# Mixture-of-experts tiles with the first-layer weights stationary instead of the input tile

## The diff under test

The first product has its operands exchanged: 128-column blocks of the first weights are stationary and the transposed input moves, so the hidden tile comes out of TensorE already transposed. Its copy by VectorE and the four transposes fall away with their signals. ScalarE copies the 128 x 512 first weights of each tile's expert from `W1E` into one of two fixed slots, two tiles ahead, and loads the expert number for it into a register. VectorE adds the bias straight from the product's PSUM bank. The pipeline is one step shorter between the first and the second product.

```diff
--- before.py
+++ after.py
@@ -117,6 +117,7 @@
         tile_in = ROOM[:, 0:GN].rearrange("p (c d) -> p c d", d=D)
         tile_out = ROOM[:, GN:2 * GN].rearrange("p (c d) -> p c d", d=D)
         tile_inT = ROOM[:, 3 * GN:3 * GN + 2 * P].rearrange("p (c n) -> p c n", c=2)
+        w1_slot = (ROOM[:, 4 * GN:5 * GN], ROOM[:, 7 * GN:8 * GN])
         B1E = sb("B1E", [P, NE, FC])
         ident_rw = sb("ident_rw", [P, P + NE])
         ident = ident_rw[:, 0:P]; rw = ident_rw[:, P:P + NE]
@@ -164,7 +165,7 @@
         base = sb("base", [P, NE]); regi = sb("regi", [P, NE], I32); regf = sb("regf", [P, NE])
         pads = sb("pads", [P, NE], I32); tiles = sb("tiles", [P, NE]); ends = sb("ends", [P, NE]); jump = sb("jump", [P, NE])
         seqi = sb("seqi", [P, LIST], I32); seq = sb("seq", [P, LIST])
-        row_at = sb("row_at", [P, LIST], I32); expert_at = sb("expert_at", [P, LIST], I32); pair_at = sb("pair_at", [P, LIST + 3], I32); eight_at = sb("eight_at", [P, (LIST - 3) // 4], I32)
+        row_at = sb("row_at", [P, LIST], I32); expert_at = sb("expert_at", [P, LIST + 1], I32); pair_at = sb("pair_at", [P, LIST + 3], I32); eight_at = sb("eight_at", [P, (LIST - 3) // 4], I32)
         st = sb("st", [P, GT, 6]); mv = sb("mv", [P, GT, 2]); ve = sb("ve", [P, GT]); rstd = sb("rstd", [P, GT])
         xn = sb("xn", [P, GT, D]); xn2 = part(GT * D).rearrange("p (t d) -> p t d", d=D)
         st2, st3 = (sb(f"st{k}", [P, GT, 6]) for k in (2, 3))
@@ -215,8 +216,8 @@
         gate_act = sem("gate_act"); gate_dve = sem("gate_dve")
 
         tile_ld = [sem(f"tile_ld{c}") for c in range(4)]; tile_st = [sem(f"tile_st{c}") for c in range(4)]
-        e_T, e_in, e_h, e_hc, e_hT, e_add, e_relu, e_y, e_yc = (
-            signal(n, lead=2) for n in ("e_T", "e_in", "e_h", "e_hc", "e_hT", "e_add", "e_relu", "e_y", "e_yc"))
+        e_w, e_T, e_in, e_h, e_add, e_relu, e_y, e_yc = (
+            signal(n, lead=2) for n in ("e_w", "e_T", "e_in", "e_h", "e_add", "e_relu", "e_y", "e_yc"))
 
         y_ld = [signal(f"y_ld{c}", 16 * 2 * GT) for c in range(2)]; y_mul = signal("y_mul", 2); y_add = signal("y_add")
         r_mul = signal("r_mul"); r_swp = signal("r_swp"); r_x = signal("r_x")
@@ -288,16 +289,16 @@
         def tile_pipeline(eng, step):
 
 
-            step(Place(-1, 1), True, False, False, False)
-            step(Place(-1, 2), True, True, False, False)
-            step(Place(-1, 3), True, True, True, False)
+            step(Place(-1, 0), True, False, False, False)
+            step(Place(-1, 1), True, True, False, False)
+            step(Place(-1, 2), True, True, True, False)
+            step(Place(-1, 3), True, True, True, True)
             with eng.Fori(0, (LIST - 3) // 4) as j:
                 for q in range(4):
                     step(Place(j, q), True, True, True, True)
             j = (LIST - 3) // 4
-            step(Place(j, 0), False, True, True, True)
-            step(Place(j, 1), False, False, True, True)
-            step(Place(j, 2), False, False, False, True)
+            step(Place(j, 0), False, False, True, True)
+            step(Place(j, 1), False, False, False, True)
 
         block = ctx.enter_context(nc.Block())
 
@@ -684,7 +685,7 @@
                 n[0] += 1
                 ins.then_inc(act_set, 1)
 
-            for sig in (a_row, e_in, e_relu):
+            for sig in (a_row, e_w, e_in, e_relu):
                 sig.open(act)
             act.wait_ge(ld_first, 16 * N_FIRST)
             def deviation(g):
@@ -754,15 +755,23 @@
             act.wait_ge(gate_dve, 1)
             act.activation(g2, m2[:, :], ACT.Exp).then_inc(gate_act, 1)
 
-            def step(place, ahead, first, middle, last):
+            act.wait_ge(paired, 1)
+            act.wait_ge(ld_exp, 32)
+            act.wait_ge(pe_set, E_CT)
+
+            def step(place, staged, ahead, middle, last):
                 if ahead:
                     hold(act, e_T, place.at(1))
                     hold(act, e_h, place.at(-1))
                     act.activation(tile_inT[:, place.slot(1) % 2, :], PS[:, 2 + place.slot(1) % 2, 0:P], ACT.Copy).then_inc(e_in.sem, 1)
                 if middle:
-                    hold(act, e_add, place.at(-1))
-                    hd = hid[:, 0, 2 + place.slot(-1) % 2, :]
+                    hold(act, e_add, place.at(0))
+                    hd = hid[:, 0, 2 + place.slot(0) % 2, :]
                     act.activation(hd, hd, ACT.Relu).then_inc(e_relu.sem, 1)
+                if staged:
+                    expert = act.value_load(expert_at[0:1, bass.ds(place.at(2), 1)], min_val=0, max_val=NE - 1)
+                    hold(act, e_h, place.at(0))
+                    act.activation(w1_slot[place.slot(2) % 2], W1E[:, bass.ds(expert, 1), :].rearrange("p o f -> p (o f)"), ACT.Copy).then_inc(e_w.sem, 1)
             tile_pipeline(act, step)
             act.wait_ge(vb_ones, 2)
 
@@ -902,7 +911,7 @@
                 ins.then_inc(dve_set, 1)
                 dve.wait_ge(dve_set, n[0])
 
-            for sig in (placed, e_hc, e_add, e_yc):
+            for sig in (placed, e_add, e_yc):
                 sig.open(dve)
             for done in tile_st:
                 dve.sem_inc(done, 16)
@@ -1087,10 +1096,11 @@
             assert n[0] == D_WUS, n[0]
 
             then(dve.tensor_scalar(listf, listf, float(NE - 1), None, ALU.min))
-            then(dve.tensor_copy(expert_at[:, :], listf))
+            then(dve.memset(expert_at[:, LIST:LIST + 1], 0))
+            then(dve.tensor_copy(expert_at[:, 0:LIST], listf))
             then(dve.memset(pairf, 0.0))
             then(dve.tensor_scalar(pairf[:, 0:LIST], listf, float(NE), None, ALU.mult))
-            then(dve.tensor_tensor(pairf[:, 3:LIST + 3], pairf[:, 3:LIST + 3], listf, ALU.add))
+            then(dve.tensor_tensor(pairf[:, 2:LIST + 2], pairf[:, 2:LIST + 2], listf, ALU.add))
             then(dve.tensor_copy(pair_at[:, :], pairf))
             quad = pairf[:, 3:LIST].rearrange("p (j q) -> p j q", q=4)
             for q in range(1, 4):
@@ -1127,24 +1137,19 @@
             assert n[0] == D_WIDX, n[0]
             dve.wait_ge(ld_exp_b, 32)
 
-            def step(place, ahead, first, middle, last):
-                if first:
+            def step(place, staged, ahead, middle, last):
+                if middle:
                     c = place.slot(0) % 2
+                    expert = dve.value_load(expert_at[0:1, bass.ds(place.at(0), 1)], min_val=0, max_val=NE - 1)
                     hold(dve, e_h, place.at(0))
-                    hold(dve, e_hT, place.at(-2))
-                    dve.tensor_copy(hid[:, 0, c, :], W[c][:, :]).then_inc(e_hc.sem, 1)
-                if middle:
-                    c = place.slot(-1) % 2
-                    expert = dve.value_load(expert_at[0:1, bass.ds(place.at(-1), 1)], min_val=0, max_val=NE - 1)
-                    hold(dve, e_hT, place.at(-1))
-                    hold_apart(dve, e_y, place.at(-3))
+                    hold_apart(dve, e_y, place.at(-2))
                     dve.tensor_tensor(hid[:, 0, 2 + c, :].rearrange("p (c n) -> p c n", c=FC), PS[:, c, :].rearrange("p (c n) -> p c n", c=FC),
                                       bc(B1E[:, bass.ds(expert, 1), :].rearrange("p o c -> p (o c)"), P), ALU.add).then_inc(e_add.sem, 1)
                 if last:
-                    c = place.slot(-2)
-                    expert = dve.value_load(expert_at[0:1, bass.ds(place.at(-2), 1)], min_val=0, max_val=NE - 1)
-                    hold(dve, e_y, place.at(-2))
-                    dve.wait_ge(tile_st[c], place.round(-2) * 16 + 16)
+                    c = place.slot(-1)
+                    expert = dve.value_load(expert_at[0:1, bass.ds(place.at(-1), 1)], min_val=0, max_val=NE - 1)
+                    hold(dve, e_y, place.at(-1))
+                    dve.wait_ge(tile_st[c], place.round(-1) * 16 + 16)
                     dve.sem_inc(passed["DVE"])
                     dve.tensor_tensor(tile_out[:, c, :], W[2 + c % 2][:, 0:P], B2E[:, bass.ds(expert, 1), :].rearrange("p o d -> p (o d)"), ALU.add).then_inc(e_yc.sem, 1)
 
@@ -1352,7 +1357,7 @@
                 ins.then_inc(pe_set, 1)
                 assert n[0] == at, (n[0], at)
 
-            for sig in (a_T, a_rT, e_T, e_h, e_hT, e_y):
+            for sig in (a_T, a_rT, e_T, e_h, e_y):
                 sig.open(pe)
             pe.wait_ge(ld_first, 16 * N_FIRST)
             pe.wait_ge(pool_set, P_SET)
@@ -1430,43 +1435,38 @@
             pe.wait_ge(ld_exp, 32)
             eight = [None]
 
-            def step(place, ahead, first, middle, last):
-
-                if isinstance(place.j, int):
-                    two = pe.value_load(pair_at[0:1, place.at(1):place.at(2)], min_val=0, max_val=NE * NE - 1)
-                else:
-                    if place.q == 0:
-                        eight[0] = pe.value_load(eight_at[0:1, bass.ds(place.j, 1)], min_val=0, max_val=NE ** 8 - 1)
-                    two = eight[0] // NE ** (2 * place.q) % (NE * NE)
```

(33 more changed lines are left out.)

## The program it belongs to

```python
probs = jax.nn.softmax(h_flat @ router_w, axis=-1)
gates, idx = jax.lax.top_k(probs, 2)
gates = gates / gates.sum(-1, keepdims=True)
combine = zeros((N, 8)).at[arange(N)[:, None], idx].add(gates)
hid  = relu(einsum('nd,edf->nef', h_flat, exp_w1) + exp_b1)   # d = 128, f = 512
eout = einsum('nef,efd->ned', hid, exp_w2) + exp_b2
y    = einsum('ned,ne->nd', eout, combine)
```

## The kernel as it stood

| what | value |
|---|---|
| median of 3 runs | 596.73 us (596.25 to 597.32) |
| the profiled execution | 596.48 us, span 594.7 us |
| PE busy | 445.8 us (75%) |
| DVE busy | 415.5 us (70%) |
| ACT busy | 261.7 us (44%) |
| POOL busy | 325.8 us (55%) |
| granted TensorE clock, mean | 0.961 |
| PE busy from 180 to 300 us | 118.7 of 120 us, granted clock 1.00 |

### One profiled run, no edit

How to read it: one execution, slowest core, us unless ns; L and a number is a source line. 1 busy time by engine, 2 the same in 40 slices (tenths; PEclk the granted TensorE clock), 3 DMA queues, 4 the chain that set the end, 5 groups by cost and what they waited for, 6 DMA issues and landing times.

```text
span 594.7 us, 17512 instructions
## 1 busy us (share of the span) xinstructions
PE 445.8 (75%) x5377; PEld 321.8 (54%) x5378; DVE 415.5 (70%) x1156; ACT 261.7 (44%) x459; POOL 325.8 (55%) x385
## 2 busy tenths in 40 slices
PE   0323322344999999999998327999999999999980
PEld 0212222232676767776766214676777777677760
DVE  0478888777666666666665067999889999947564
ACT  0442121300333333333333105667687778886750
POOL 3577776774778962400000688868778665333331
PEclk9999999999999999999999657999999999999996
DMA  6499777732455333111110111111000100000011
GB/s 157 84 268 161 142 143 138 142 94 72 106 130 120 77 79 75 53 53 53 53 53 27 45 40 33 34 27 32 17 24 22 42 16 21 3 20 20 3 35 35
DMA packets 119192, 40.93 MB, mean 69 GB/s; under 512 B 86703, under 2 KB 113187, under 8 KB 119139
## 3 DMA queue, kind: packets, MB, share of 16 engines
q1 hardware_dynamic: 113906, 29.43, 22.5%
q0 software_dynamic: 5232, 10.77, 6.4%
HBM read 27.90 MB, written 12.27 MB: 68 GB/s over the span
## 4 chain that ended last, share of the span: by engine, by line
PE 66%; DVE 13%; issue 6%; POOL 5%; ACT 3%; SPq 2%; DMA 1%; DVEq 1%; POOLq 0%; ACTq 0%
PE W L1460 12%; PE W L1469 11%; PE PS L1452 5%; PE W L1570 5%; PE W L1579 5%; PE W L1529 5%; PE W L1548 4%; PE PS L1382 3%; PE W L1538 3%; PE W L1493 2%; PE PS L1518 2%; POOL expert_in_rows L555 2%; PE PS L1446 2%; DVE xn L933 2%; SPq L384 2%
## 5 line engine op out<-in xcount | busy, mean ns | idle before, releaser
L765 ACT ACTIVATE hid<-hid 128x512 f32<-128x512 f32 x71 | 44.8, 630 | 91.2 <-DVE hid L1141 91.2
L1460 PE MATMUL W<-EXP,hid 128*128 x568 | 78.3, 281 | 1.5 <-ACT hid L765 1.0
L555 POOL DMA_INDIRECT expert_in_rows<-ROOM,pos_g x64 | 63.8, 997 | 24.3 <-issue 18.8
L1469 PE MATMUL W<-EXP,ROOM 128*128 x142 | 75.4, 614 | 1.3 <-issue 1.3
L1460 PEld LDWEIGHTS W<-EXP,hid 128*128 128x128 f32 x568 | 68.9, 191 | 9.0 <-issue 8.9
L1141 DVE TENSOR_TENSOR hid<-PS,B1E 128x512 f32<-128x512 f32 x71 | 49.1, 691 | 24.7 <-issue 15.9
L1135 DVE COPY hid<-W 128x512 f32<-128x512 f32 x71 | 49.0, 691 | 17.8 <-PE W L1469 15.6
L622 POOL TENSOR_TENSOR EXP<-EXP,mx 128x512 f32<-128x512 f32 x32 | 33.7, 1052 | 30.9 <-DVE mx L1216 30.5
L581 POOL TENSOR_TENSOR BIAS<-BIAS,ot x32 | 39.4, 1269 | 16.5 <-DMA BIAS<-fside_Bx16xSxS_dram 16.5
L591 POOL COPY EXP<-vm 128x64 f32<-128x64 f32 x2 | 0.4, 230 | 82.4 <-PE W L1460 82.4
L1452 PE MATMUL PS<-ident_rw,hid 128*128 128x128 f32 x284 | 43.5, 276 | 0.1
(11 more groups left out here) (282 smaller groups left out, 1037.6 us busy)
## 6 DMA issues: line engine op xcount, KB each, us to landing
BIAS<-fside_Bx16xSxS_dram SPq DMA_DIRECT2D x128, 64.0 KB
ROOM<-expert_in_rows SPq DMA_DIRECT2D x71, 64.0 KB, 1.8
expert_out_rows<-ROOM SPq DMA_DIRECT2D x71, 64.0 KB
EXP<-L_cond_exp_w_dram SPq DMA_DIRECT2D x1, 2048.0 KB, 9.5
out_dram<-ot SPq DMA_DIRECT2D x8, 256.0 KB, 2.3
expert_in_rows<-ROOM,pos_g POOLq DMA_INDIRECT x64
w<-L_cond_W_dram SPq DMA_DIRECT2D x2, 256.0 KB
B2E<-L_cond_exp_b_dram SPq DMA_DIRECT2D x1, 512.0 KB, 8.1
```

What stands on the lines that cost most here:

```text
L555: pool.indirect_dma_start(out=hrows[:, :], out_offset=bass.IndirectOffsetOnAxis(ap=pos_g[:, c, k, t:t + 1], axis=0), in_=hrow[:, c, t, 0:D ...
L765: act.activation(hd, hd, ACT.Relu).then_inc(e_relu.sem, 1)
L1460: ins = pe.matmul(W[2 + c][:, 0:P], hid[:, 0, 2 + c, k * P:(k + 1) * P], W2E[:, bass.ds(last_expert, 1), k, :].rearrange("p o d -> p (o d) ...
L1469: pe.matmul(W[c][:, :], tile_inT[:, c, :], W1E[:, bass.ds(first_expert, 1), :].rearrange("p o f -> p (o f)"), start=True, stop=True).then_ ...
```

## Measured

Faster: a run takes 2.8% less time than it did.

The changed kernel takes 579.91 us (median of 4 runs, 579.67 to 580.5), the kernel before, run beside it, 596.49 us (596.23 to 597.32). The ratio is 0.9721, with a 95% interval from 0.9704 to 0.9738: 16.6 us less. The spans of the two profiles differ by 16.0 us (594.7 and 578.7).

The account below looks back on a forecast made before the run. TensorE was taken to bound the expert stage: bare step 1.9 us plus about 0.3 exposed register work, put at 2.25 against near 2.5 before; 71 x 0.25 is about 18 us less, so 579 us, range 566 to 592.

Parts of the forecast that it names:

- The sum: Whole expert stage: 71 steps with 0.25 us less each, about 18 us, giving 579 us.
- 1.9 and 0.3 on average: TensorE's expert step: bare matmul sum 1.9 us, plus about 0.3 us average exposed register work; forecast step 2.25 us.
- TensorE's own sum: TensorE's expert step: 0.11 input transpose, 0.90 first product (before 0.86), 0.90 second product, 1.9 us bare.
- The time that shows behind short passes: TensorE's expert step: register work exposed 0.7 us more in one step of four, 0.1 to 0.2 in the others.
- such a chain on ScalarE: ScalarE's expert step: 0.63 + 0.63 + 0.28 us plus a register load, about 1.9 us, still below the step.
- TensorE sets the pace: Expert stage: TensorE's back-to-back work bounds the step, 2.30 us, or 2.91 when loading packed expert numbers.
- the copy that VectorE loses: VectorE in the expert step: its 0.69 us copy goes away; no gain was counted for it.
- The way to the other side: ScalarE's register load and copy stretch the add, relu, second-layer loop to 2.6 us, 604 us; slower had chance 0.08.

## Looking back

### Why the prediction was right, and which of its steps were not

**The main cause.** The change leaves out the four transposes of the hidden tile, which shortens TensorE's packed step from 2.30 to 1.90 us, and it takes VectorE's 0.69 us copy of the hidden tile, with its hand-overs (the waits on both sides of it), out of the loop. The steady step falls from 2.515 to 2.225 us. Either part alone gives little: with the transposes alone taken out of the kernel before the steady step was still 2.46 (its time as a whole, 626.6 us, holds one step of 32.8 us that has another cause), and with the copy alone taken out 2.435 (591.4 us). Taken away one after the other, the parts of the 0.29 us are these: the copy, and TensorE's register work for the first product (finding the address of the expert's weights), give 0.13 (2.385, 587.1 us); 0.04 comes with the other form of the first product and its waits, not taken apart; the transposes give the last 0.12, since four idle ones put back into the changed kernel raised its step to 2.345 (584.4 us). Their own length is 0.43, but 0.31 of it filled gaps that were there.

**The sum came out partly by luck.** Predicted were 71 steps with 0.25 us less each, 18 us, and 579 us. Measured were 16.6 us and 579.9 us. The prediction's own terms, 1.9 and 0.3 on average, add up to 2.2 and not to the 2.25 that it went on with; with 2.2 the gain would have been about 22 us and the time 575. From the spans: 70 steady steps with 0.29 less are 20.3 us; the drain behind the last tile is 2.9 us shorter; SyncE's slow stretch takes back about 5.3 us (20 steps from 198 to 248 us, at 2.49 in place of 2.225) and the first four steps about 1.9 us (11.76 us where before had 11.04 and a steady saving would give 9.88). 20.3 + 2.9 - 5.3 - 1.9 is 16.0 us. Neither the drain nor the last two terms were in the prediction. Together they take 4.3 us off the gain, and the rounding up from 2.2 happened to cover that.

**TensorE's own sum was right.** The prediction had 0.86 us for the first product going to 0.90 and a bare step of 1.9. Measured are 0.89 and 1.90, and with the second product's register work left out single steps did take 1.89. The weights stationary in four blocks cost eight weight loads in place of two, and they stay hidden: the load ahead of the first product begins at 273.41, inside the second product's last pass, and the product at 273.52. The Trainium skill, in "TensorE: Matmul & The Clock Gate" under "Step-by-step: what each phase is for", says that weight loads are drawn ahead of matmuls in flight; this trace agrees.

**The time that shows behind short passes: right in size, wrong in shape and only partly in cause.** The prediction let register work on TensorE show between the short passes with 0.7 us in one step of four and 0.1 to 0.2 in the others, 0.3 on average. Measured are 0.46 and 0.28, 0.32 on average. With the register work for the second product left out the step fell only to about 2.13 (577.2 us), so 0.1 of it is shown to be register work. In that kernel the second product then waits for VectorE's add and ScalarE's relu, and VectorE's round of about 2.1 us, 0.75 to 1.11 of it ahead of the bias add, is the step. The prediction looked for such a chain on ScalarE and did not see it on VectorE. That the 0.75 to 1.11 are VectorE's register load is read from the program and the rows; no run took it away.

**"TensorE sets the pace" was too simple.** In the kernel before the engine was busy 118.7 of 120 us, and yet it was not the only limit: a step took 2.515 us where its packed matmuls take 2.30, and the stops between them can count as busy: the row of the four transposes is 0.60 us long, and the next product begins 0.44 or 0.59 us behind its start. When the transposes were out, VectorE's copy, add and output add with the gaps between them filled a step of 2.37 us, and VectorE and TensorE, each waiting for the other, held the mean at 2.46. The prediction named the copy that VectorE loses and gave it no worth; taken out alone it is worth 0.08 a step, as the relu behind VectorE's add then ends 0.07 us before the four transposes begin and not 0.12 after, in time for the second product. The register work of the first product, which also went, is worth 0.05 a step (593.7 us when taken from the kernel before by itself). Copy and register work taken out together gave 2.385 and 587.1 us, so the two simply add.

**SyncE's queue was not in the prediction, and it set the pace in a third of the stage.** For 32 tiles it issues a tile load, a tile store and a bias load for each tile, with a register load, and needs about 2.53 us for them (198.02 to 208.16 us for four rounds after, 198.65 to 208.80 before). A step of 2.515 hid that. At 2.22 the stores fall behind by 0.3 us a tile; the four output buffers cover this until 198 us, and from there VectorE waits for stores to land. With the bias loads spread over twice as many tiles the stretch vanished and the kernel took 575.9 us.

**The way to the other side did not come.** The prediction's strongest rival was that ScalarE's copy and register load stretch the loop to 2.6 us. With the copy left out of all but two tiles the kernel took 580.5 us against 579.9 with it: ScalarE, busy 28.6 of 44 us with the copy, has room for it between one relu and the next.

### What to carry to other kernels

An engine that is busy 99% of a stage need not be its only limit: add up the round of each engine and queue, gaps for register loads included, before counting what work taken from one of them is worth. When a step gets shorter, ask which queue was just fast enough for the old one; here it was the DMA issues of SyncE, and moving half of the bias loads to later tiles was worth another 4 us. Work that must be done between two short instructions shows where the same work behind a long one did not, so a removed instruction can give back less than its own length: here the four transposes, 0.43 us long, gave 0.12.

### What the runs showed of the hardware that was not expected

In the run without the transposes, VectorE's bias add reads both inputs from SBUF; in all other kernels one comes from PSUM. It took 0.69 us as a rule, but one of them did not end while GpSimd added the mask to the attention bias, also from SBUF. VectorE's rows and GpSimd's row in that run's timeline:

```profile
188.71 0.69 DVE L1135 COPY hid<-W 128x512 f32<-128x512 f32 x1 [0.29 <-PE W L1462]
189.69 29.59 DVE L1141 TENSOR_TENSOR hid<-hid,B1E 128x512 f32<-128x512 f32 x1 [0.29 <-DVE hid L1135]
219.21 0.28 DVE L1149 TENSOR_TENSOR ROOM<-W,B2E 128x128 f32<-128x128 f32 x1
```

```profile
189.45 29.29 POOL L581 TENSOR_TENSOR BIAS<-BIAS,ot  x24
```

One add of 0.69 us lasted 29.59 us, as long as 24 GpSimd instructions in a row, and held the whole pipeline for one step of 32.8 us. It did not go that way each time: while GpSimd made the other eight of its 32 additions, from 264.60 us on, four of VectorE's adds took 1.55 to 1.82 us each. Why the first one never got its turn is not shown. The same 32 additions on GpSimd leave VectorE's adds at 0.69 us in the kernel before, where the first input is in PSUM. The Trainium skill, in "SBUF — State Buffer" under "Who interferes with whom", says that a VectorE instruction with two SBUF inputs contends with a GpSimd instruction that reads SBUF. The trace agrees, with 29.59 and 1.55 to 1.82 us in place of 0.69.
